# Load order, order of transposes and splits, and zero products at the start of a two-layer Perceiver kernel

### What is the reference?

```
h = layernorm(x)
q, k, v = h @ wq.T, ctx @ wk.T, ctx @ wv.T
w = where(mask == 0, 0, softmax(q @ k.T / 8))      # all 512 columns as one head
x = x + reshape((w @ v).T) @ proj_w.T + proj_b     # reshape back to 64 x 512 per batch
h = layernorm(x)                                 # self-attention, 16 heads of 32, q and k also times Wp
x = x + softmax(q @ k.T / sqrt(32)) @ v
h = layernorm(x)                                 # feed-forward with sign weights
x = x + s2 * (relu(s1 * relu(s0 * [h, -h] @ K0) * 2 @ K1) * 2) @ K2
```

### What does the change do?

The query and key weight product goes to banks 0, 1, 6, 7; seven products of a tile of zeros run on TensorE before the weights are there. The first two tiles are transposed ahead of the last weight chunk, and copied and split ahead of the product; a projection uses the product's low part last. Tiles 2 and 3 are loaded between the two halves of the context columns, the bias and tiles 4 to 7 between those of the context rows, and the self-attention's small inputs ahead of the later context. In the self-attention the attention weights of tile s = 0 are transposed ahead of the next rows, and copied ahead of the values; the low split of the rows is awaited where it is first used. In the sign layers six hidden tiles are split before the last two row tiles are normalised.

```diff
         sp.dma_start(self.wqT[:, :, :], rows(io["s0_wqT"])).then_inc(self.raw_in, 16)
         sp.dma_start(self.wk_raw[:, :, :], rows(io["s0_wk"])).then_inc(self.raw_in, 16)
         sp.dma_start(self.wv_raw[:, :, :], rows(io["s0_wv"])).then_inc(self.raw_in, 16)
+
+    def load_small(self, sp):
+        io = self.io
         sp.wait_ge(self.set_ok, 1)
         for g in range(4):
             sp.dma_start(self.wpT[32 * g:32 * g + 32, 32 * g:32 * g + 32], io["s0_wpT"]).then_inc(self.small_in, 16)
...
             aT_hi, aT_lo = outputs
         small = slot("small", [P, 4])
         cT, cN = context if context is not None else (slot("cT", [P, 2, KC, CTX]), slot("cN", [P, 2, MC, D]))
+        if x is not None:
+            idle = sb("idle", [P, CTX], BF16)
+            idle_ok = sem("idle_ok")
         bank = core.bank
         S_BANK = ET_BANK = AT_BANK = [0, 1]
         X_BANK = O_BANK = [2, 3]
         Q_BANK = [4, 5]
         AV_BANK = Y_BANK = [6, 7]
-        M_BANK = [4, 5, 6, 7] if biases is None else [0, 1, 4, 5]
+        M_BANK = [0, 1, 6, 7] if biases is None else [0, 1, 4, 5]
 
         qk_in = [sem(f"qk_weights_in{k}") for k in range(KC)]
         small_in = sem("small_in")
+        bias_in = sem("bias_in")
         first_x_in = sem("first_x_in")
         ident_in = sem("identity_in")
+        second_x_in = sem("second_x_in")
         rest_x_in = sem("rest_x_in")
         const_ok = sem("constants_set")
         v_in = sem("value_weights_in")
...
 
         rows_v = ctx_rows.rearrange("(t b) (c p) d -> t p b c d", b=2, p=P)
         cols_v = ctx_cols.rearrange("(t b) (c p) m -> t p b c m", b=2, p=P)
-        n_small = 2 if proj is not None else 3
+        n_small = 1 if proj is not None else 2
         n_v = 2 if proj is not None else 1
 
         @block.sync
...
                     tiles = x.rearrange("(t p) d -> p t d", p=P)
                     sp.dma_start(xres[:, 0:2, :], tiles[:, 0:2, :]).then_inc(first_x_in, 16)
                     sp.dma_start(ident[:, :], identity).then_inc(ident_in, 16)
-            sp.dma_start(bias_sb[:, :], out_bias.partition_broadcast(P)).then_inc(small_in, 16)
+            if x is None:
+                sp.dma_start(bias_sb[:, :], out_bias.partition_broadcast(P)).then_inc(bias_in, 16)
             if context is not None:
                 sp.dma_start(vw_sb[:, :, :], vw.rearrange("(c p) n -> p c n", p=P)).then_inc(v_in, 16)
             if proj is not None:
...
             for s in range(2):
                 for b in range(2):
                     sp.dma_start(cT[s][:, b, :, :], cols_v[s, :, b, :, :]).then_inc(ct_in[s], 16)
-            if x is not None:
-                sp.dma_start(xres[:, 2:TILES, :], tiles[:, 2:TILES, :]).then_inc(rest_x_in, 16)
+                if s == 0 and x is not None:
+                    sp.dma_start(xres[:, 2:4, :], tiles[:, 2:4, :]).then_inc(second_x_in, 16)
             if freed is not None:
                 sp.wait_ge(*freed["rest"])
             for s in range(2):
                 for b in range(2):
                     sp.dma_start(cN[s][:, b, :, :], rows_v[s, :, b, :, :]).then_inc(c_in[s], 16)
+                if s == 0 and x is not None:
+                    sp.dma_start(bias_sb[:, :], out_bias.partition_broadcast(P)).then_inc(bias_in, 16)
+                    sp.dma_start(xres[:, 4:TILES, :], tiles[:, 4:TILES, :]).then_inc(rest_x_in, 16)
             if context is None:
                 sp.dma_start(vw_sb[:, :, :], vw.rearrange("(c p) n -> p c n", p=P)).then_inc(v_in, 16)
             if proj is not None:
                 sp.dma_start(proj_sb[:, :, :], proj.rearrange("(c p) n -> p c n", p=P)).then_inc(v_in, 16)
+            if following is not None:
+                following.load_small(sp)
             if successor is not None:
 
                 sp.wait_ge(m_done, KC)
...
                         mm = pe.transpose(bank[X_BANK[s]][:, k * P:(k + 1) * P], xn[s][:, k * P:(k + 1) * P], ident[:, :])
                     mm.then_inc(xT_done, 1)
 
-            def project_queries(n, half):
+            def project_queries(n, half, first=False):
 
                 if half == 0:
                     pe.wait_ge(xhi_ok, 2 * n + 2)
                     pe.wait_ge(xlo_ok, 2 * n + 2)
                 for a in range(2):
                     c = 2 * half + a
-                    for m, (l, r) in enumerate(((m_hi, xT_hi), (m_lo, xT_hi), (m_hi, xT_lo))):
+                    for m, (l, r) in enumerate(((m_hi, xT_hi), (m_hi, xT_lo), (m_lo, xT_hi))):
+                        if first and c == 0 and m == 2:
+                            pe.wait_ge(m_lo_ok, KC)
                         for k in range(KC):
                             mm = pe.matmul(bank[Q_BANK[half]][:, a * PT:(a + 1) * PT], l[:, k, c * P:(c + 1) * P], r[:, k, :],
                                            start=(m == 0 and k == 0), stop=(m == 2 and k == KC - 1), skip_group_check=True)
                 mm.then_inc(q_done, 1)
 
 
+            if x is not None:
+
+                pe.wait_ge(idle_ok, 1)
+                for n in range(7):
+                    pe.matmul(bank[4][:, :], idle[:, 0:P], idle[:, :], start=True, stop=True)
             for k in range(KC):
+                if k == KC - 1:
+                    if x is not None:
+                        pe.wait_ge(ident_in, 16)
+                    transpose_x(0)
                 pe.wait_ge(qk_in[k], 32)
                 for c in range(KC):
                     if freed is not None and k == 0 and c == 2:
...
                     mm = pe.matmul(bank[M_BANK[c]][:, :], qw_sb[:, k, c * P:(c + 1) * P], kw_sb[:, k, :], start=(k == 0), stop=(k == KC - 1))
                     if k == KC - 1:
                         mm.then_inc(m_done, 1)
-            if x is not None:
-                pe.wait_ge(ident_in, 16)
-            transpose_x(0)
             if biases is not None:
 
                 pe.wait_ge(prep, 2)
...
                 mm = pe.matmul(bank[7][:, KC:KC + 1], ones[:, :], b_sum[:, 2:3], start=True, stop=True, skip_group_check=True)
                 mm.then_inc(rows_done, 1)
             pe.wait_ge(m_hi_ok, KC)
-            pe.wait_ge(m_lo_ok, KC)
+            if biases is not None:
+                pe.wait_ge(m_lo_ok, KC)
             for half in range(2):
-                project_queries(0, half)
+                project_queries(0, half, first=True)
             if biases is not None:
                 pe.wait_ge(dve_prep, 1)
             def turn(i, last):
...
                     mm.then_inc(eT_done, 1)
                     if s == 0 and not last:
                         project_queries(i + 1, 0)
+                    if s == 0 and last and following is not None:
+                        following.fold(pe, (0,))
                     if s == 0 and last and successor is not None:
 
                         pe.wait_ge(xhi_ok, 2 * i + 4)
                         pe.wait_ge(successor.lo_ok, 1)
                         successor.project_keys(pe, 0, front, bank[Q_BANK[0]], 2 * i + 4)
                 if last and following is not None:
-                    following.fold(pe, (0, 1))
+                    following.fold(pe, (1,))
                 for s in range(2):
 
                     pe.wait_ge(x_ok, 2 * i + s + 1)
...
                                              bias=u_col[:, c:c + 1], scale=scale)
                     ins.then_inc(qT_ok, 1)
 
+            for s in range(2):
+                copy_x(0, s)
             for c in range(KC):
                 act.wait_ge(m_done, c + 1)
                 act.copy(m_hi[:, c, :], bank[M_BANK[c]][:, :]).then_inc(m_hi_ok, 1)
-            for s in range(2):
-                copy_x(0, s)
             if proj is None:
                 act.wait_ge(dve_prep, 1)
             for half in range(2):
...
                 dve.wait_ge(dot_ok, 3 * n + 3)
 
 
+            if x is not None:
+                dve.memset(idle[:, :], 0.0).then_inc(idle_ok, 1)
             if following is not None:
                 following.clear(dve)
             dve.memset(core.spare[:, 1:2], 0.0).then_inc(x_ok, 2)
...
 
                 dve.tensor_scalar(mask_sb[:, :], mask_sb[:, :], 0.0, None, ALU.not_equal).then_inc(prep, 1)
                 dve.wait_ge(prep, 2)
+            split_x(0)
             for c in range(KC):
                 dve.wait_ge(m_hi_ok, c + 1)
                 dve.tensor_tensor(m_lo[:, c, :], bank[M_BANK[c]][:, :], m_hi[:, c, :].bitcast(F32), ALU.subtract).then_inc(m_lo_ok, 1)
-            split_x(0)
             if proj is None:
                 dve.wait_ge(rows_done, 1)
                 dve.tensor_scalar(w_row[:, :], bank[6][:, :], scale, None, ALU.mult)
...
                 dve.wait_ge(dve_prep, 1)
                 row_constants(0)
             if x is not None:
-                dve.wait_ge(rest_x_in, 16)
+                dve.wait_ge(second_x_in, 16)
 
             layernorm(2, 1)
 
...
                 if last and following is not None:
```

(43 more changed lines are left out.)

### What does the profiler show before the change?

The page is one execution under the profiler, slowest core; times in us unless marked ns, Lnnn a source line. Parts: engine busy times, 40 slices in busy tenths (PEclk is TensorE's granted clock), DMA queues, the critical chain, the costliest instruction groups (busy, mean ns, idle before and its releaser), DMA issues.

```text
span 1098.8 us, 16820 instructions
## 1 busy us (share of the span) xinstructions
PE 1057.8 (96%) x6165; PEld 661.4 (60%) x6165; DVE 638.2 (58%) x1115; ACT 347.2 (32%) x984; POOL 204.7 (19%) x201
## 2 busy tenths in 40 slices
PE   7899989999899999999999999999999999999897
PEld 4466648888444444444444465566789697887433
DVE  2454255887666632156763255457775937569677
ACT  1232235666531111031111032236342514225534
POOL 0111001333122222000000711131314122140002
PEclk9999999999999999999999999999999999999899
DMA  9966912000124581014545469974000000031105
GB/s 332 387 242 218 361 50 77 2 1 15 35 88 136 197 12 26 1 52 126 184 126 183 171 225 368 362 277 154 1 1 1 1 0 0 1 115 55 58 1 76
DMA packets 68593, 129.59 MB, mean 118 GB/s; under 512 B 9408, under 2 KB 13504, under 8 KB 68160
## 3 DMA queue, kind: packets, MB, share of 16 engines
q1 hardware_dynamic: 67680, 127.38, 35.6%
q0 software_dynamic: 864, 1.57, 1.2%
HBM read 120.92 MB, written 8.01 MB: 117 GB/s over the span
## 4 chain that ended last, share of the span: by engine, by line
PE 72%; issue 10%; DVE 7%; POOL 4%; SPq 2%; DMA 2%; ACT 1%; POOLq 0%; DVEq 0%; ACTq 0%
PE bank L2096 25%; PE bank L449 5%; PE bank L2123 5%; PE bank L941 4%; PE bank L419 4%; PE bank L380 3%; PE bank L2324 3%; PE bank L948 2%; PE bank L1565 2%; PE bank L1639 2%; PE bank L2359 2%; PE bank L494 2%; PE bank L483 2%; PE bank L469 2%; DMA xres<-in_x_dram 2%
## 5 line engine op out<-in xcount | busy, mean ns | idle before, releaser
L2141 ACT ACTIVATE f_act<-bank,f_sgn 128x512 f32<-128x512 f32 x64 | 44.0, 687 | 267.7 <-PE bank L2096 254.8
L2096 PE MATMUL bank<-f_a_hi,f_w 128*128 128x512 f16 x512 | 115.7, 379 | 0.0
L2096 PE MATMUL bank<-f_a_lo,f_w 128*128 128x512 f16 x512 | 115.7, 379 | 0.0
L2096 PEld LDWEIGHTS bank<-f_a_lo,f_w 128*128 x512 | 50.1, 98 | 60.4
L2096 PEld LDWEIGHTS bank<-f_a_hi,f_w 128*128 x512 | 50.1, 98 | 60.2
L2195 DVE CAST f_b_hi<-f_act 128x512 f16<-128x512 f32 x32 | 26.7, 833 | 95.3 <-ACT f_act L2141 89.4
L1855 DVE TENSOR_TENSOR s_e<-s_pair,s_tables 128x512 f32<-128x512 f32 x64 | 41.4, 688 | 36.9 <-POOL s_kT L1933 21.6
L419 PE MATMUL bank<-x_cT,x_qT 128*64 128x512 f32 x256 | 59.6, 608 | 0.0
L449 PE MATMUL bank<-x_cN,x_eT 128*64 128x512 f32 x256 | 56.9, 596 | 0.0
L1737 ACT ACTIVATE s_e<-bank,s_nmax 128x64 f32<-128x64 f32 x128 | 38.1, 338 | 31.5 <-DVE s_nmax L1800 31.3
L711 DVE TENSOR_TENSOR x_aT_lo<-bank,x_aT_hi 128x512 fp32r<-128x512 f32 x16 | 11.1, 691 | 60.8 <-ACT x_aT_hi L574 60.8
(11 more groups left out here) (338 smaller groups left out, 2258.5 us busy)
## 6 DMA issues: line engine op xcount, KB each, us to landing
x_cT<-in_ctx_cols_dram SPq DMA_DIRECT2D x32, 1024.0 KB, 8.9
x_cN<-in_ctx_rows_dram SPq DMA_DIRECT2D x32, 1024.0 KB, 10.6
f_upper_bits<-in_f_w_dram SPq DMA_DIRECT2D x20, 256.0 KB, 3.9
f_row<-in_f_wg_dram SPq DMA_DIRECT2D x11, 256.0 KB, 3.0
f_long_row<-in_f_wd_dram SPq DMA_DIRECT2D x4, 704.0 KB, 6.0
f_row<-in_f_wu_dram SPq DMA_DIRECT2D x11, 256.0 KB, 2.7
f_part<-in_f_wgT_dram SPq DMA_DIRECT2D x8, 352.0 KB, 3.4
f_part<-in_f_wuT_dram SPq DMA_DIRECT2D x8, 352.0 KB, 3.2
```

Of the source, the lines that this page charges most:

```text
L2096: mm = pe.matmul(h_bank[s][:, :], weights(2 * i + s, k), part[:, k, cols], start=(n == 0 and k == 0), stop=(n == 1 and k == k_chunks - 1))
L2141: act.activation(act32[s][:, :], h_bank[s][:, :], ACT.Relu, scale=sgn[:, layer % 2:layer % 2 + 1]).then_inc(h_read, 1)
```

### How long did it take before?

| what | value |
|---|---|
| time, median of three runs | 1101.36 us |
| profiled execution: time, span | 1100.58 us, 1098.8 us |
| TensorE products busy | 1057.8 us (96%) |
| VectorE, ScalarE, GpSimd busy | 58%, 32%, 19% |
| 0 to 27.5 us: TensorE busy, DMA | 21.64 us, 332 GB/s |
| 27.5 to 55 us: TensorE busy, DMA | 24.39 us, 387 GB/s |
| TensorE records in 4-6, 6-8, 8-10, 10-12, 12-14 us | 3, 4, 4, 6, 6 (granted clock 1.00) |
| granted clock at 33.0-37.8, 37.8-42.5, 42.5-46.4 us | 0.89, 0.75, 1.00 |
| 296 to 302 us: TensorE busy, granted clock | 2.80 us, 0.80 |

### What was predicted before the run?

The prediction took TensorE, busy 96% of the span, to bound the kernel, and summed its stops: 2 + 0.8 + 4.3 + 2.4 - 2.5 + 4 + 3 = 14 us off 1101.4, giving 1087.5 us, range 1081 to 1095.

### Faster or slower?

Change in run time: -1.3%.

The kernel after takes 1085.78 us (median of four runs, 1084.72 to 1086.53) against 1101.26 us for the kernel before beside it: ratio 0.9872, 95% interval 0.9848 to 0.9896, so 15.5 us or 1.3% faster. The forecast was 1087.5 us in a range of 1081 to 1095.

A forecast was written before the change was run, and what follows sets the result against it.

The forecast's parts named there:

- The wait for the self-attention's small weights: Self-attention's small inputs: loading them early ends TensorE's 2.4 us wait, a gain of 2.4 us.
- The start (products of zeros, earlier transposes): First cross-attention: zero products bring the faster rate forward, about 2 us; earlier transposes hide most of a 1.8 us wait, 0.8 us.
- Tiles 2 and 3 loaded earlier: First cross-attention: ends the 3.1 us wait for normalised rows and the 0.75 clock behind it, together about 4.3 us.
- The value weights' copy: First cross-attention: ScalarE's scaling of attended rows stands behind this copy, at about 43 us: minus 2.5 us.
- Self-attention: Weights copied ahead of the values: the 4.4 us wait goes, less a new 0.4 us; 4 us in the sum.
- Sign layers: Sign layers: splitting before normalising ends most of the 3.2 us wait and the clock of 0.80 there, 3 us.

### Why was the prediction nearly right, and where its terms were not?

The kernel became 15.5 us faster (1101.26 to 1085.78 us); 14 us were forecast. **The main cause is that the change takes away stops of TensorE, which is busy 96% of the time and so passes on whatever it waits; the largest were a wait for input rows and a wait for VectorE in the sign layers, each 5.0 us with the fallen clock behind it.** With the loads of the bias and the row tiles alone put back in their old order the kernel took 1092.04 us, 6.3 us of the gain gone; with the normalising of the last two row tiles put back ahead of the hidden splits it took 1088.26 us, 2.5 us gone; with the self-attention's order put back 1087.14 us, 1.4 us gone. By time only the first stands clear of the noise (ratios to the kernel before of 0.9903 to 0.9956, against 0.9848 to 0.9896 for the whole change); the other two stand on their traces, which show 3.3 and 1.6 us. The wait for the self-attention's small weights (2.4 us before, none after) was not undone by a run; its 2.7 us are read from the two traces only, where the two score stages around it start 7.49 us apart before and 4.83 us after.

*The start (products of zeros, earlier transposes): 2.8 us forecast, 2.8 us measured at the first scores.* Without the zeros the first scores start at 28.58 us, with them at 26.52 us, and in the kernel before at 29.31 us: 2.1 us for the zeros, where 2 were forecast, and 0.7 us for the order of the transposes and copies, where 0.8 were. The seven products of zeros run from 1.20 to 4.37 us, and the weight product's records then take 592 ns nearly from the first; without them six records take 1061 ns. The first 24 records take 11.36 us with the zeros and 13.29 us without. The kernel without the zeros but with all else took 1086.04 us, too close to 1085.78 us to be told apart by time; by its trace 1.6 us of the gain at the self-attention's start are the zeros'.

*Tiles 2 and 3 loaded earlier: 4.3 us forecast, 5.0 us measured.* The mechanism was right and has two halves. One is the wait itself. The other is the clock behind it: the kernel before was granted 0.75 in the stretch after the wait, and its scores took 4.81 us instead of 3.65. That the clock follows TensorE's pause was shown by filling it: with the loads in the old order and 20 products of zeros in the pause, the rows landed at the same time, the granted clock stayed at 1.00 (0.62 without the zeros), the scores took 3.65 us instead of 5.78, and the kernel went from 1092.04 to 1090.47 us.

What the prediction had not seen is that this term and the one before it are not a sum. With the bias and the row tiles loaded in the old order and all the rest of the change, TensorE came to the wait 2.6 us earlier and stood there 4.71 us instead of 2.36 us. The start's gain exists only because the rows came earlier too.

*The value weights' copy: 2.5 us of giving back forecast, 0.5 us measured.* The forecast had ScalarE's scaling of the attended rows held up behind its copy of the value weights. The moment was right: ScalarE began this copy at 43.54 us, after a wait for the output weights, where 43 us had been worked out from the loads. The size was wrong since the forecast set the attended rows against the moment their first product ends. TensorE does both tiles' products with the context rows in one go (7.09 us, 38.61 to 45.70 us) before it asks for them, and so only waited 0.39 us.

*Self-attention: 4 us forecast, 1.6 us measured.* This is the term that failed. A wait of 0.9 us in each of the first three turns and 1.8 us in the last was taken as the price of each turn. It was that only in the first and last (28.23 to 27.16 us, 28.93 to 27.99 us). In a middle turn of the kernel before ScalarE's last exponentials ended at 229.22 us, 0.09 us ahead of the transposes that need them, so an earlier end of VectorE's copies had nothing to win there. In the kernel after the wait for VectorE's copies was replaced by 1.1 and 1.2 us of waits for the exponentials in each, and the turns went from 29.01 and 28.93 us to 29.17 and 29.20 us. What makes them so long is VectorE's work and then ScalarE's, one behind the other: from its last copy of one turn (219.28 us) to the row maxima of the next (235.00 us) VectorE waits for no other engine, and from there ScalarE works without a pause to its last exponentials (247.74 us). Taking about 1.2 us of copies a turn away from ScalarE (values left incomplete) shortened one middle turn by 1.0 us, and left the other as it was, because VectorE's unpacking, ahead of the maxima that the exponentials wait for, took 1.05 us longer there. So TensorE's waits in these turns stand for a chain of VectorE and ScalarE, which the new order did not shorten; on which of the two less work would give more was not settled.

*Sign layers: 3 us forecast, 5.0 us measured.* The forecast took 3.0 us for the wait of 3.2 us and the clock together. VectorE had waited 1.1 us for GpSimd and normalised for 2.6 us before it split a hidden tile. All of the wait went, and with it 1.7 us of half clock behind it. The kernel with the normalising put back shows both apart: it lost 3.3 us in this stage, with the pause (3.10 us) but no fall of the clock. So far as these two profiled executions show, the gain of 5.0 us is thus 3.3 us of order and 1.7 us of a fall that the kernel before met and the other did not.

So the total came out well partly by luck: against the forecast the self-attention gave 2.4 us less, the value weights and the sign layers 2.0 us more each, the rows 0.7 us and the small weights 0.3 us more, and the kernel from the second sign layer on took 0.7 us longer than before. By the spans that makes 15.9 us instead of 14.

### What carries over to other kernels?

A wait in the profile of the engine that bounds the kernel is worth its length only if the next engine isn't due at the same moment: look in the timeline for what else ends there, as ScalarE's exponentials did here, and whether other engines' work alone fills the turn. A gain ahead of a transfer that lands at a fixed time is lost in the wait for it, so bring the load forward first and the work second. And add to the price of a pause on TensorE what the clock takes behind it, but as a possibility, not a certainty.

### What did the runs show of the hardware?

Pauses of about the same length did and did not bring the clock down: 3.20 us in the kernel before was followed by a stretch granted 0.50, 3.10 us in the kernel with the normalising put back by one granted 1.00. The Trainium skill, "TensorE: Matmul & The Clock Gate", section "What's actually happening", says that the clock has two levels and that the point at which it steps up at a kernel's start varies from run to run. The two levels show in these traces, as 0.50 and 1.00; whether a fall behind a pause varies in the same way from run to run, one profiled execution of each kernel can't show. At the start of the program the view's column of the granted clock misleads: it reads 1.00 from the first slice, while the weight product's first records in the kernel before take 1057 ns and start 0.85 us apart, and later ones take 592 ns and start 0.43 us apart. The trace's own list of granted clocks has its first entry (1.00) only at 9.43 us in the kernel before, at 9.91 us in the kernel without the zeros and at 5.05 us in the kernel after, just where the records become short.

VectorE's unpacking of the sign weights (two operands in SBUF) took 2.28 us in one turn and 3.33 us in the same turn of another kernel. In the kernel after it began at 203.59 us, while GpSimd was adding the bias to two row tiles. These two additions took 4.75 us, where they take 2.53 us in the first turn, without VectorE beside them; the second of them and the unpacking:

```profile
203.52 3.50 POOL L1260 TENSOR_TENSOR xres<-xres,s_out_bias 128x512 f32<-128x512 f32 x1
...
203.59 2.28 DVE L1182 TENSOR_TENSOR f_w<-f_upper_bits,f_lower_bits  x1
```

The addition ended at 207.02 us, 1.14 us behind the unpacking. In the kernel without three of ScalarE's four copies the same two came out the other way round:

```profile
203.97 1.27 POOL L1262 TENSOR_TENSOR xres<-xres,s_out_bias 128x512 f32<-128x512 f32 x1
204.06 3.33 DVE L1184 TENSOR_TENSOR f_w<-f_upper_bits,f_lower_bits  x1
205.21 2.24 POOL L1237 TENSOR_TENSOR x_mv<-x_mv,eps 128x2 f32<-128x2 f32 x1
```

The addition ended at 205.24 us, the unpacking 2.15 us behind that, and GpSimd's next operation, on two columns, took 2.24 us instead of 0.19 us and ended at 207.45 us, with the unpacking. The Trainium skill, "SBUF — State Buffer", section "SBUF: two separate sides", says that the two engines share a pair of ports as an exclusive lock, that whoever starts first keeps it for the whole instruction and that the other blocks. Both traces agree that one of the two stood still until the other's end. Which one it will be can't be read from the recorded starts: in both, the addition's record begins first, by 0.08 and 0.09 us.
